# A hybrid block kernel: the gates' bias product in float32r, two level copies moved to ScalarE, and a new order of turns

**Trace summary.** The page is one execution under the profiler, slowest core; times in us unless marked ns, Lnnn a source line. Parts: engine busy times, 40 slices in busy tenths (PEclk is TensorE's granted clock), DMA queues, the critical chain, the costliest instruction groups (busy, mean ns, idle before and its releaser), DMA issues. The chain is left out here.

```text
span 620.9 us, 11444 instructions
## 1 busy us (share of the span) xinstructions
PE 545.5 (88%) x4352; PEld 414.3 (67%) x4352; DVE 389.6 (63%) x979; ACT 272.6 (44%) x629; POOL 218.8 (35%) x206
## 2 busy tenths in 40 slices
PE   2786899799999899997899699789999989999596
PEld 1565587576757666767588578567676866767385
DVE  6876747964556745476766764875555874556621
ACT  2501531376651676632522434057754267651232
POOL 5554256202335003352274226601334301435133
PEclk9756999999999999998999799999999999999799
DMA  8000000000000000001000100000000000000000
GB/s 288 24 2 0 2 1 1 1 2 1 2 1 1 1 1 2 1 3 34 1 1 3 34 1 1 1 2 1 1 2 2 1 1 1 1 2 1 17 2 17
DMA packets 6645, 7.10 MB, mean 11 GB/s; under 512 B 696, under 2 KB 5824, under 8 KB 6336
## 3 DMA queue, kind: packets, MB, share of 16 engines
q1 hardware_dynamic: 6592, 6.38, 3.1%
HBM read 5.33 MB, written 1.05 MB: 10 GB/s over the span
## 5 line engine op out<-in xcount | busy, mean ns | idle before, releaser
L885 PE MATMUL banks<-w,big 128*128 128x128 f32 x1024 | 126.0, 276 | 1.4 <-DVE big L1265 0.9
L885 PEld LDWEIGHTS banks<-w,big 128*128 128x128 f32 x1024 | 121.6, 192 | 7.6 <-issue 3.1
L680 ACT ACTIVATE big<-banks,cols 128x512 f32<-128x512 f32 x128 | 88.0, 702 | 78.8 <-PE banks L758 77.8
L590 POOL TENSOR_TENSOR x<-x,big 128x512 f32<-128x512 f32 x32 | 41.7, 1303 | 197.8 <-DVE x L1256 138.0
L756 PE MATMUL banks<-fxh,w1h 128*128 128x512 f32 x128 | 60.2, 470 | 4.3 <-ACT big L680 4.1
L941 PE MATMUL banks<-big 128*64 128x512 f32 (+3 forms) x384 | 57.0, 439 | 0.0
L590 POOL TENSOR_TENSOR x<-x,part 128x512 f32<-128x512 f32 x28 | 35.8, 1279 | 59.2 <-DVE part L1265 59.0
L595 POOL TENSOR_TENSOR rr<-ssv,mhalf 128x16 f32<-128x16 f32 x16 | 46.6, 2912 | 24.7 <-DVE ssv L1326 24.7
L713 ACT ACTIVATE big<-banks 128x512 f32<-128x512 f32 (+1 forms) x96 | 45.1, 546 | 18.3 <-PE banks L926 18.3
L757 PE MATMUL banks<-fxl,w1h 128*128 128x512 f32 x128 | 51.0, 399 | 0.0
L758 PE MATMUL banks<-fxh,w1l 128*128 128x512 f32 x128 | 50.7, 396 | 0.0
(11 more groups left out here) (222 smaller groups left out, 1045.0 us busy)
## 6 DMA issues: line engine op xcount, KB each, us to landing
x<-in_x SPq DMA_DIRECT2D x4, 256.0 KB, 3.1
big<-in_w1L SPq DMA_DIRECT2D x1, 1024.0 KB, 5.8
w<-in_w2L SPq DMA_DIRECT2D x1, 1024.0 KB, 10.6
result<-xout SPq DMA_DIRECT2D x4, 256.0 KB, 2.3
big<-in_WbvT SPq DMA_DIRECT2D x1, 512.0 KB
wbo<-in_WboT SPq DMA_DIRECT2D x1, 512.0 KB
xn<-in_x SPq DMA_DIRECT2D x2, 256.0 KB, 10.4
wa_all<-in_WaT SPq DMA_DIRECT2D x1, 320.0 KB, 3.7
```

The source lines that it names most:

```text
L590: pool.tensor_tensor(y[:, :, :], x[:, :, :], part[n % 2], ALU.add).then_inc(k.gives("f_acc"), 1)
L680: act.activation(hbuf[:, i % HBUF, :], bank_of(use)[:, :], ACT.Relu, bias=b1c[:, i:i + 1]).then_inc(drained(use), 1)
L885: ins = mm(bank_of(use)[:, cs(c)], hbuf[:, i % HBUF, cs(c)], w2[:, i, :], start=(i == 2 * n), stop=(i > 2 * n))
```

**Old kernel.**

| | busy us | share of the span | instructions |
|---|---|---|---|
| PE (TensorE matmul) | 545.5 | 88% | 4352 |
| PEld (weight load, overlaps PE) | 414.3 | 67% | 4352 |
| DVE (VectorE) | 389.6 | 63% | 979 |
| ACT (ScalarE) | 272.6 | 44% | 629 |
| POOL (GpSimd) | 218.8 | 35% | 206 |

**Task.**

```python
x = x + attn_a(layernorm(x))   # decayed linear attention, 4 heads: q_exp, k_exp, state decays by w per token
x = x + ffn(layernorm(x))      # mixture of 8 experts, 2 chosen per token
x = x + attn_b(layernorm(x))   # 16 heads, squared Taylor kernel, causal, RMS norm, Wo
x = x + ffn(layernorm(x))

def ffn(x, gate_w, gate_b, w1, b1, w2, b2):
    probs = softmax(x @ gate_w.T + gate_b)
    topk_vals, topk_idx = top_k(probs, 2)
    h = relu(einsum('bsd,edh->bseh', x, w1) + b1)
    expert_out = einsum('bseh,eho->bseo', h, w2) + b2
    return sum(expert_out[chosen] * topk_vals)
```

**Modification.**

1. The gates' bias product. The gate is split into a high part (float32r) and a remainder. Three 32-column groups, high, low, high, are stacked in `gst`, transposed to 96 partitions at once, and multiplied in one float32r product with `b2s`, which holds the high part of b2, the high part again, and its low part. VectorE gets three small operations per expert phase. Before, the product was a float32 one of 128 x 128.
2. The levels are taken in the order 5, 6, 2, 3, 4. The two widest (32 and 64 columns) need no mask: ScalarE copies their blocks (two and one instruction). VectorE keeps three masked copies instead of five.
3. Setup. The powers of the decay come from two ScalarE exponentials over ramps instead of a chain of doublings on VectorE. The low parts of the weights of attention B and the scaling of Wo leave GpSimd in "first" and become VectorE steps in the slot `a1_f0`. The low part of w1 is made in two halves.
4. Turns. Every slot of both passes has a string of its own, and the steps of attention A have a new order.

```diff
-LEVELS = range(2, 7)
+LEVELS = (5, 6, 2, 3, 4)
+PLAIN = 2
...
-STEPS_S = ["s_set", "s_w0", "s_pow", "s_mask", "s_w1", "s_lo0", "s_lm", "s_w2", "s_lo2", "s_split", "s_end"]
+STEPS_S = ["s_mask", "s_w0", "s_set", "s_pow", "s_w1", "s_lo0", "s_lm", "s_lo2", "s_lo1", "s_end"]
+STEPS_W = ["s_w2", "s_w3", "s_lo3", "s_lo4", "s_lo5"]
...
+SLOTS = (("a1_f0", "b0_f1", "b1_g0", "a0_g1"), ("a3_f2", "b2_f3", "b3_g2", "g1"))
...
-            def s_split():
-
-                pool.wait_ge(S("wb_in"), WB_IN)
-                pool.wait_ge(S("w_hi"), 5)
-                pool.tensor_tensor(wbvl[:, :], wbvin, f32(wbvh[:, :]), ALU.subtract).then_inc(S("b_split"), 1)
...
-                    pool.tensor_tensor(lo[:, :, u, :], src, f32(hi[:, :, u, :]), ALU.subtract).then_inc(S("b_split"), 1)
-                pool.tensor_scalar(wbo[:, :, :], wbo[:, :, :], gcol, None, ALU.mult).then_inc(S("b_split"), 1)
...
+            def s_pow():
+
+                act.wait_ge(S("ramps"), 1)
+                act.activation(wpow[:, :], down[:, :], ACT.Exp, scale=decay[:, 0:1]).then_inc(S("powers"), 1)
+                act.activation(wrev[:, :], up[:, :], ACT.Exp, scale=decay[:, 0:1]).then_inc(S("powers"), 1)
...
+            def a_cp(i):
+
+                if i >= PLAIN:
+                    return
+                if i == 0:
+                    act.wait_ge(S("a_pmat"), k.at("a_pmat", 1))
+                act.wait_ge(S("a_levf"), k.at("a_levf", 2 * HA))
+                n = 2 ** LEVELS[i]
+                blocks = P // (2 * n)
+                for b in range(blocks):
+                    r = slice(2 * n * b, 2 * n * b + n)
+                    d = banks[r, 0:HA, i % 2 * HALF:(i % 2 + 1) * HALF].rearrange("p h (c b n) -> p h c b n", b=blocks, n=n)[:, :, :, b, :]
+                    ins = act.activation(pmat[r, :, :, 2 * n * b + n:2 * n * (b + 1)], d, ACT.Copy)
+                ins.then_inc(k.gives("a_levp"), 1)
...
-                act.activation(gTs[0:E, :], bank_of("f_gT")[0:E, :], ACT.Copy).then_inc(drained("f_gT"), 1)
+                act.activation(gTs[0:96, :], bank_of("f_gT")[0:96, :], ACT.Copy).then_inc(drained("f_gT"), 1)
...
-                pe.wait_ge(S("f_gate"), k.at("f_gate", 1))
-                transposes("f_gT", lambda c: gate[:, c, :], E)
+                pe.wait_ge(S("f_gst"), k.at("f_gst", 2))
+                transposes("f_gT", lambda c: gst[:, c, :, :].rearrange("p a n -> p (a n)"), 96)
...
-                    ins = mm(bank_of("f_b")[:, cs(c)], gTs[:, cs(c)], b2z[:, :], start=True, stop=True)
+                    ins = mm(bank_of("f_b")[:, cs(c)], gTs[:, cs(c)], b2s[:, :], start=True, stop=True)
...
-            def s_pow():
-                dve.wait_ge(S("w"), 1)
...
+                elif i in (0, 2):
+                    r = slice(i // 2 * (NT // 2), i // 2 * (NT // 2) + NT // 2)
+                    dve.wait_ge(S("w1_hi"), 1)
+                    tt(w1l[:, r, :], w1in[:, r, :], f32(w1h[:, r, :]), ALU.subtract).then_inc(S("w1_lo"), 1)
+                elif i == 3:
+                    dve.wait_ge(S("wbv_hi"), 1)
+                    tt(wbvl[:, :], wbvin, f32(wbvh[:, :]), ALU.subtract).then_inc(S("b_split"), 1)
...
+                    dve.wait_ge(S("wb_in"), WB_IN)
+                    ts(wbo[:, :, :], wbo[:, :, :], gcol, None, ALU.mult).then_inc(S("b_split"), 1)
...
             def a_cp(i):
 
-                if i == 0:
+                if i < PLAIN:
+                    return
+                if i == PLAIN:
                     dve.wait_ge(S("a_pmat"), k.at("a_pmat", 1))
...
+                dve.wait_ge(S("f_gate"), k.now("f_gate"))
+                copy(ghi[:, :, :], gate[:, :, :]).then_inc(k.gives("step_f_dve"), 1)
+                dve.wait_ge(S("step_f_dve"), k.now("step_f_dve"))
+                copy(gst[:, :, 0:3:2, 0:E], f32(ghi[:, :, :]).unsqueeze(2).broadcast_to([P, CH, 2, E])).then_inc(k.gives("f_gst"), 1)
+                tt(gst[:, :, 1, 0:E], gate[:, :, :], f32(ghi[:, :, :]), ALU.subtract).then_inc(k.gives("f_gst"), 1)
```

More of the change, by code:

```diff
@@ L133 @@
 BANK_USES, BANK_COUNT = bank_uses()
-STEPS_S = ["s_set", "s_w0", "s_pow", "s_mask", "s_w1", "s_lo0", "s_lm", "s_w2", "s_lo2", "s_split", "s_end"]
-PHASES = {"first": ((STEPS_M, 0), (STEPS_A, 0), (STEPS_S, 0), (STEPS_M, 1)), "a1_f0": ((STEPS_A, 1), (STEPS_F, 0), (STEPS_N, 0)),
+STEPS_S = ["s_mask", "s_w0", "s_set", "s_pow", "s_w1", "s_lo0", "s_lm", "s_lo2", "s_lo1", "s_end"]
+STEPS_W = ["s_w2", "s_w3", "s_lo3", "s_lo4", "s_lo5"]
+PHASES = {"first": ((STEPS_M, 0), (STEPS_A, 0), (STEPS_S, 0), (STEPS_M, 1)), "a1_f0": ((STEPS_A, 1), (STEPS_F, 0), (STEPS_N, 0), (STEPS_W, 0)),
@@ L139 @@
           "b0_f1": ((STEPS_B, 0), (STEPS_F, 1), (STEPS_N, 1)), "b1_g0": ((STEPS_B, 1), (STEPS_F, 0), (STEPS_M, 0)),
           "a0_g1": ((STEPS_A, 0), (STEPS_F, 1), (STEPS_M, 1)), "g1": ((STEPS_F, 1),)}
+PHASES.update({"a3_f2": ((STEPS_A, 1), (STEPS_F, 0), (STEPS_N, 0)), "b2_f3": PHASES["b0_f1"], "b3_g2": PHASES["b1_g0"][:2]})
+SLOTS = (("a1_f0", "b0_f1", "b1_g0", "a0_g1"), ("a3_f2", "b2_f3", "b3_g2", "g1"))
 TURNS = {
-    "first": "2000122211112111231111111112111111111111132111111321121111121111111",
@@ L143 @@
-    "a1_f0": "0101001011100010110000101110011001110100001111011011100001010100000100002000000200020",
-    "b0_f1": "0000101000000100111101100111010001010001000011100001010000110110110100000000011100000001000200000020"
+    "first": "000131111222211121112111111131112111131121111111111121111111211111",
+    "a1_f0": "001010101101010011100000011111100311110000111013300000131000000111100103000100020002000020",
+    "b0_f1": "1000100000100010011110110101000010100101110000100000000100110110100001000011010110000000100020000020"
@@ L145 @@
              "0002000",
-    "b1_g0": "0000100010000101100110101101000100001100001100001010000110111010100001000001101001002001000000000000"
-             "0100202",
-    "a0_g1": "0011001010111000001010210111010001110000010110011000100010100011001000000100110001202",
+    "b1_g0": "0000100010000100100101000011010010110010011100000002011010110111010000100100010010100000101000000000"
+             "2200000",
+    "a0_g1": "0101100101110111011110011001000111001001010000011000000111021000001000010001000000202",
@@ L149 @@
+    "a3_f2": "0010101010110011111110111011100001111000110010010000000110010100000001000000202000020",
+    "b2_f3": "0000100010000100111110110101000011010001000101100001010000011010100001001000110000011000100000200000"
+             "2002000",
+    "b3_g2": "0001001000000100111101100111000101010001000011100001010000110100110000000001100000100100000000000001"
+             "0001",
 }
@@ L186, in hybrid_block_kernel @@
         nscale, decay0, gcol, b1c = cols[:, 4:5], cols[:, 5:6], cols[:, 6:7], cols[:, 7:7 + NT]
-        decay = sb("decay", [P, 2])
+        decay = sb("decay", [P, 1])
         wpow = sb("wpow", [P, P + 1])
         wrev = sb("wrev", [P, P + 1])
+        ones, minus, down, up = (sb(n, [P, P + 1]) for n in ("ones", "minus", "down", "up"))
         w1h, w1l = sb("w1h", [P, NT, P], F32R), sb("w1l", [P, NT, P], F32R)
         w2 = sb("w2", [P, NT, P])
-        b2r, b2z = sb("b2r", [E, C]), sb("b2z", [P, C])
+        b2r, b2s = sb("b2r", [E, C]), sb("b2s", [P, C], F32R)
         gw, gwh, gwl = sb("gw", [P, E]), sb("gwh", [P, P], F32R), sb("gwl", [P, P], F32R)
@@ L204, in hybrid_block_kernel @@
         half, sgn = sb("half", [P, 1]), sb("sgn", [P, 1])
-        lmask = sb("lmask", [P, len(LEVELS), CH * 64], U8)
+        lmask = sb("lmask", [P, len(LEVELS) - PLAIN, CH * 64], U8)
         mhalf, phalf = sb("mhalf", [P, 16]), sb("phalf", [P, 8])
@@ L231, in cutr @@
             return bigr[:, at * T:(at + n) * T].rearrange("p (j n) -> p j n", n=T)
-        w1in = cut(31, 4).rearrange("p (i n) -> p i n", i=NT)
-        wbvin = cut(35, 2)
+        w1in = cut(33, 4).rearrange("p (i n) -> p i n", i=NT)
+        wbvin = cut(31, 2)
         wqkin = cut(30).rearrange("p (a n) -> p a n", a=2)
-        lmask_f = cut(29)[:, 0:len(LEVELS) * 64].rearrange("p (i n) -> p i n", n=64)
+        lmask_f = cut(29)[:, 0:(len(LEVELS) - PLAIN) * 64].rearrange("p (i n) -> p i n", n=64)
         xTs = sb("xTs", [P, T + 1])
@@ L272, in hybrid_block_kernel @@
         both = sb("both", [P, CH, E])
-        gTs = sb("gTs", [P, T])
+        gTs, gst, ghi = sb("gTs", [P, T], F32R), sb("gst", [P, CH, 3, 32]), sb("ghi", [P, CH, E], F32R)
         hbuf = cut(34, 6).rearrange("p (i n) -> p i n", i=HBUF)
@@ L389, in run @@
                 k.runs = {"a": (2, 1), "b": (2, 0), "f": (4, 0), "m": (2, 2), "n": (2, 0)}
[L390 to L396, removed]
+                for name in SLOTS[it]:
+                    slot(ORDER[name], "g" in name)
             k.it = None
@@ L488, in s_mask @@
                 pool.memset(lmask_f, 1.0).then_inc(S("pool_setup"), 1)
-                for i, j in enumerate(LEVELS):
+                for i, j in enumerate(LEVELS[PLAIN:]):
                     m = lmask_f[:, i, :].rearrange("p (b n) -> p b n", n=2 ** j)
@@ L498, in s_mask @@
```

(76 more changed lines are left out.)

18 lines of the change are left out of this document (7 added, 11 removed), and 6 rows, old and new, of the table STEPS_A.

**After the run.** Slower: a run takes 0.96% more time than it did.

The changed kernel takes 629.38 us (median of 4 runs, 628.25 to 630.3) against 623.66 us for the kernel before in the same measurement: ratio 1.0096, 95% interval 1.0076 to 1.0115. It is slower by about 6 us, and the time lies above the range of the prediction. The profiled execution took 628.25 us, the shortest of the four; its span is 626.2 us.

A forecast was written before the change was run, and what follows sets the result against it. TensorE was taken to bound the kernel from about 60 us on, with VectorE nearly full and then a chain of waits in the first stage. 624.6 - 5 - 4 - 2 = 613.6 us; predicted 613.5 us, between 606 and 621.

The forecast's parts named there:

- 5 us for the gates' bias product in float32r: Gates' bias product: 32 float32r records in place of 64 records taking 9.0 us, saving 5 us.
- 4 us in the first stage: First stage, row 0 alone: masked copies and GpSimd's splits leave, less splits returning as VectorE work next slot; saves 4 us.
- 2 us for a new order of turns: Other slots: new turns may close some of TensorE's gaps of about 7.5 us in 100; 2 us taken.
- way to 634 us: Slots: ReLUs wait for level scores, 2 us gaps in 7 slots, bias product stays dear; about 634 us, slower 0.05.
- 2 to 4 us of TensorE's time left for the float32r records: Gates' bias product: 32 float32r records at 0.06 to 0.12 us each, 2 to 4 us in all.
- all of it TensorE's: Gates' bias product: the whole 5 us saving is TensorE's, which sets the pace from about 60 us on.
- the experts' tiles would cover VectorE's three added operations: Before the gate's transposes: three small VectorE operations lengthen the way, but experts' tiles fill that time; no cost taken.
- the two copies left VectorE: First stage: two masked copies taking 2.50 us leave VectorE's full stretch.
- GpSimd's splits left: First stage: splits leave GpSimd, and with them VectorE's 1.83 us wait for GpSimd before the last sum.
- a chain of waits decide: First stage, between 40 and 60 us: no engine is full, so a chain of waits decides; no size given.
- hardly waited for: Other slots: the two masked copies, 2.50 us for each attention A, were hardly waited for.
- only TensorE's own work or its gaps move the end of the slots: From about 60 us on: TensorE, busy 92.47 us of 100, sets the pace; only its work or few gaps count.

**Why the prediction was wrong.**

The prediction added up three savings: 5 us for the gates' bias product in float32r, 4 us in the first stage, and 2 us for a new order of turns, 11 us in all. The kernel became 6 us slower. The turns account for 9 of these 17 us, the rest of the change for 8.

**The new turns.** The prediction had the new order of the steps close some of TensorE's gaps, minus 2 us. This is the step that failed first, and it is the main cause of the slowdown: the new turns opened gaps. The new turns alone, on the kernel before, cost 10 us (ratio 1.0164, 1.0143 to 1.0184); the changed kernel with the slots' old turns put back runs at 0.9983 (0.9968 to 0.9999), 7 us faster than with the new ones. The prediction's text named this danger ("open gaps of 2 us in each of 7 slots") in its way to 634 us, with a chance of 0.05 for slower, and nothing in the rows of before had supported either sign of the term. In the traces the turns' share is spread. In the changed kernel it is 0.7 us in the slot behind the first stage (attention A of one row beside the experts of the other, a1_f0 in the turns), 1.0 us in the slot behind it (b0_f1, attention B), 1.8 us in the third (b1_g0, attention B) and 1.0 us in attention A's two slots in the middle; on the kernel before, the new turns alone cost 4.3 us in that slot. What was followed:

- A wait in the middle of a1_f0. The chunk states' product `a_u` (L845) moved ahead of three experts' tiles. TensorE's timeline of the kernel after:

```profile
69.43 0.55 PE L766 MATMUL banks<-ident,big 128*128 128x128 f32 x3
72.28 0.91 PE L845 MATMUL banks<-big 128*128 128x128 f32 x6 [2.31 <-ACT big L673]
```

  and ScalarE's:

```profile
70.95 0.23 ACT L682 ACTIVATE ex<-lg 128x32 f32<-128x32 f32 x1 [2.04 <-DVE lg L1252]
71.09 0.67 ACT L695 ACTIVATE big<-banks,cols 128x512 f32<-128x512 f32 x1
71.66 0.48 ACT L673 ACTIVATE big<-banks 128x384 f32<-128x384 f32 x1
```

  The product needs a copy that ScalarE makes at 71.66 us, since in its list the copy stands behind the softmax's exponential, which waits for the logits. Before the change TensorE did three tiles meanwhile. With only this product moved back, the wait was gone and everything up to the norm at the slot's end came 1.4 us earlier, but the last eight products then ran at half the clock (2.08 us instead of 1.19 us), and the slot went only from 62.2 to 61.7 us. The kernel took 627.03 us instead of 629.38 us.
- The end of a1_f0. The slot closes with a chain of fixed steps: the last expert's product, VectorE's scaling, GpSimd's sum, the statistics and the norm. From the start of that product to the transposes of the norm it is 9.5 us in the kernel before and 9.2 us after. The kernel before, and then the kernel after, on TensorE:

```profile
102.82 1.95 PE L885 MATMUL banks<-w,big 128*128 128x128 f32 x16
...
112.34 0.66 PE L751 MATMUL banks<-ident,xhat 128*128 128x128 f32 x4 [0.51 <-DVE xhat L1084]
114.27 1.16 PE L848 MATMUL banks<-wa_all,big 128*128 128x128 f32 x8 [1.27 <-DVE big L1189]
```

```profile
105.47 1.95 PE L904 MATMUL banks<-w,big 128*128 128x128 f32 x16
...
114.68 0.65 PE L766 MATMUL banks<-ident,xhat 128*128 128x128 f32 x4 [2.28 <-DVE xhat L1112]
116.61 1.19 PE L865 MATMUL banks<-wa_all,big 128*128 128x128 f32 x8 [1.27 <-DVE big L1224]
...
118.03 0.63 PE L772 MATMUL banks<-bxl,wqkh 128*128 128x512 f32 x1
```

  The last expert's product starts 2.65 us later (2.55 us within the slot), and the slot is 2.3 us longer. Of the 2.55 us, 1.4 us went with the wait in the middle when `a_u` was moved back, and 0.8 us is a group of attention A's products (headsum, L806) that now stands ahead of it. That the product's place sets the end is read from the traces; no run moved it by itself.
- The clock behind the gaps. Behind the two waits at the end the float32r products of the next slot last 0.63 us instead of 0.40 us and start 0.43 us apart instead of 0.235 us: TensorE is granted 0.5 of its clock, 1.2 GHz, from 117.6 to 121.0 us, where the kernel before, after waits of 0.5 and 1.3 us, kept 2.4 GHz. By the Trainium skill, page "TensorE: Matmul & The Clock Gate", Part 1, the clock is granted by how busy TensorE has been recently; by that rule, the trace agrees in that the fall comes behind waits. But the fall cannot be put down to the longer wait: in the kernel before with the bias product changed alone, the same place has the old order and waits of 0.51 and 1.27 us, and there TensorE is granted 0.5 from 116.2 to 119.6 us. Two runs in which a1_f0 ends at different clocks give the price: with B's new turns alone the slot behind it takes 87.1 us at a mean clock of 1.00, with A's new turns as well 88.2 us at 0.98, about 1.1 us. How much of this is owed to the turns is not shown.

In b1_g0, where the turns cost most in the changed kernel, TensorE did the same work (82.6 us busy with B's new turns alone, 82.45 us before), and the slot took 88.6 us instead of 86.2 us: ten waits for ScalarE and VectorE of 0.9 us at most, 5.8 us in all, stand where six had made 3.6 us. Which pair of steps is at fault was not singled out.

**The bias product.** The prediction took 5 us off, with 2 to 4 us of TensorE's time left for the float32r records. The price was a little too low: 32 records in 5.0 us against 64 in 9.0 us, 4.0 us saved. The step that failed is "all of it TensorE's", as if TensorE's time were the time of the slots, and with it that the experts' tiles would cover VectorE's three added operations. With the bias product changed alone the kernel took 625.63 us against 623.1 us, ratio 1.0033 (1.0017 to 1.0049). A slot in which TensorE was busy 95% of the time did not become shorter: 0.4 us less of work there, 0.4 us more of waiting for VectorE, which had 0.5 us more to do in three small operations. The gate's transposes waited 2.6 us over the whole kernel for these operations, 0.8 us before. Of the 3.4 us by which that trace is longer, 1.6 us came in the first stage, where two of the new small setup operations on VectorE took 0.93 and 2.35 us beside GpSimd's splits, against 0.22 and 0.28 us where GpSimd stood idle; another 1.0 us came in a1_f0, where 0.8 us is a half clock over its last eight products.

**The first stage.** The prediction took 4 us off. The stage ended at 55.6 us instead of 55.5 us. The terms named in it did occur (the two copies left VectorE, GpSimd's splits left), and the stage even began better: the first transposes start at 7.7 us instead of 10.1 us, because the big setup step moved behind them. But that step (19.61 us on) then stood ahead of the ramps, from which the powers of the decay are now made. VectorE and ScalarE of the kernel after:

```profile
19.61 0.17 DVE L1018 MEMSET headsum<- 128x128 f32 x1
...
23.81 0.43 DVE L1036 TENSOR_TENSOR_SCAN down<-ones,minus 128x129 f32<-128x129 f32 x1
```

```profile
24.54 0.40 ACT L605 ACTIVATE wpow<-down,decay 128x129 f32<-128x129 f32 x1 [0.52 <-DVE up L1037]
```

and TensorE waits 5.5 us for GpSimd's product with them, 1.9 us before the change:

```profile
26.33 0.90 PE L766 MATMUL banks<-ident,big 128*128 128x128 f32 x3 [5.47 <-POOL big L551]
```

With the powers made at the very start this wait was 1.9 us and the stage took 52.2 us, so that it had cost about 3 us there; but that trace is of the fastest execution of six, and the median of the whole, 628.27 us, is only 1.1 us below that of the changed kernel. The prediction had looked at what leaves the stage, not at what the moved setup step now stands in front of.

**What held.** The first stage, where the prediction had a chain of waits decide, became shorter when one wait of 5.5 us was taken down to 1.9 us. In the slots the level copies (the masked copies, two of which went to ScalarE) were hardly waited for: with the old turns in the changed kernel TensorE's waits for them in a1_f0 went from 2.3 us to 2.0 us, ScalarE had 1.9 and 2.0 us more to do in attention A's two slots in the middle, and these lost nothing (116.4 us against 116.9 us). That only TensorE's own work or its gaps move the end of the slots was borne out for the gaps alone: 0.4 us less of its own work in a slot moved nothing. One stretch stays open: a1_f0 remains 1.6 us longer with the old turns. There the weight steps run; TensorE was idle less than before (7.6 us against 9.4 us) and busy 3.4 us more, at a mean clock of 0.86 against 0.95, but what dropped the clock was not isolated.

**What to carry to other kernels.**

Where every engine walks one fixed list, an order is a part of the kernel like any other: change it alone and time it alone, for here it cost 7 us in the changed kernel while all the other edits together gained 1 us, and 10 us on the kernel before. A busy share of 95% does not make an engine the pace setter: look at whether the saved time turns up in a wait behind it. A lower clock behind a gap is no proof that the gap caused it: look at whether the same waits in another run left the clock alone. Before work is moved into a gap, read what in the same list stands behind it, and what the last fixed chain of the stage needs first.

**What was not expected of the hardware.**

In the kernel before with the bias product changed alone, a VectorE operation of 8 x 128 elements took 2.35 us and ended at 45.71 us, 0.14 us after a GpSimd operation of 128 x 1024 elements that had begun 0.13 us ahead of it; the one in front took 0.93 us and ended 0.08 us after GpSimd's previous one. With GpSimd idle, in the changed kernel, they take 0.28 and 0.22 us. With the powers made early, two larger setup steps on VectorE took 1.48 and 2.23 us beside GpSimd's work, 0.36 and 0.43 us in the changed kernel. The Trainium skill, page "SBUF — State Buffer", section "SBUF: two separate sides", calls the pair of ports that VectorE and GpSimd share an exclusive lock held for the whole instruction; by that rule, the trace agrees, as both operations ended just behind GpSimd's.

The float32r products of the gates' bias, with 128 moving columns, start 0.11 us apart, as far apart as the two records of each float32 product, and so do their weight loads (0.11 us). So at this width float32r halved the price (0.89 us to 0.45 us for four products) and did not bring more.
